# Causal attention between two feed-forward layers: the mask of the transposed scores as constant rows of the matmul operands

## The chip, the cores and the metric

One core of a Trainium2 chip. The metric is device time in microseconds of one launch, median of three runs.

## The reference, cut to what matters

Sixteen sequences of 256 tokens and 128 channels go through half a feed-forward layer, causal attention with 16 heads of 8 channels, and half a feed-forward layer again. The change is in the attention.

```python
x = x + 0.5 * ffn(layernorm(x))          # (16, 256, 128); weights and activations quantized in blocks of 16
A = einsum('bhqd,bhkd->bhqk', Q, K) / SCALE
A = where(tril(ones((t, t))), A, -inf)   # t = 256: two halves of 128 tokens
A = softmax(A)
x = x + (einsum('bhqk,bhkd->bhqd', A, V) @ Wo + bo)
x = x + 0.5 * ffn(layernorm(x))
```

## The kernel before

Each attention batch is one turn of a software pipeline, unrolled four times; its neighbours in time are the last turns of the first feed-forward layer and the first of the second. Q and K are split into three bf16 parts and stacked by DMA into `q_stack` and `k_stack`, 72 rows of products, three rows for the negative row maximum, and 52 constant rows that add a causal mask. The scores are computed twice. `scores` (S0 to S11) makes them query by key with the mask rows, and VectorE reduces each 128x512 bank to row maxima. The maxima are transposed, copied by ScalarE into `nmT` and put by DMA into three rows of `q_stack`; `scores_T` (ST0 to ST11) then makes the scores key by query over 75 rows, ScalarE writes their exponentials to `probs`, GpSimd (`mask`) sets the diagonal blocks of `probs` to zero above the diagonal, and TensorE multiplies `probs` by the values (`attend`). ST0 of a batch waits for the DMA of its maxima; every engine runs its steps in the fixed order `ATT_ORDER`.

Of the kernel before, what the change touches and what calls it, by code (L numbers as in the profile page):

```python
# [8 lines left out]
BF16 = mybir.dt.bfloat16  # L9
I16 = mybir.dt.int16  # L10
ALU = mybir.AluOpType
# [3 lines left out]
P = 128  # L15
T = 256
NT = T // P
H = 16
D = 8
BLOCK = 16  # L20
HG = 4
GROUPS = H // HG
CHUNKS = 3 * GROUPS
PARTS = 3
QROWS = PARTS * PARTS * D
SROWS = QROWS + PARTS
MASK_RUN = 5
MASK_ROWS = -(-T // MASK_RUN)
MASK_POWER = 25
ROWS = SROWS + MASK_ROWS  # L30
VW = 32
SLOT = VW // 2
# [60 lines left out]
ATT_UNROLL = 4  # L93
# [115 lines left out]
def wait_apart(eng, semaphore, n, passed):  # L209


    eng.wait_ge(semaphore, n)
    if not isinstance(n, int):
        eng.sem_inc(passed, 1)
# [67 lines left out]
def macaron_kernel(nc, X, Wq, Wk, Wv, Wo, bo, Wg, Wu, Wd, out):  # L282
# [14 lines left out]
    with ctx:  # L297
        def sb(name, shape, dt=F32, home=ctx):
            return home.enter_context(nc.sbuf_tensor(name, shape, dt))

        def sem(name):
            return ctx.enter_context(nc.semaphore(name))
# [3 lines left out]
        ident = sb("ident", [P, P])  # L306
        ident_bf = sb("ident_bf", [P, P], BF16)
        zeros_bf = sb("zeros_bf", [P, HG, P], BF16)
        mask_q, mask_k = sb("mask_q", [MASK_ROWS, T], BF16), sb("mask_k", [MASK_ROWS, T], BF16)
        ones = sb("ones", [PARTS, T], BF16)  # L310
        half_power = sb("half_power", [P, NT])
        minus_one = sb("minus_one", [P, NT])
# [43 lines left out]
        probs = sb("probs", [P, CHUNKS, 512])  # L356
# [76 lines left out]
        parts1_ready, parts2_ready, parts3_ready = (  # L433
            sem("parts1_ready"), sem("parts2_ready"), sem("parts3_ready"))
        parts_stored, stacks_loaded, bias_added = sem("parts_stored"), sem("stacks_loaded"), sem("bias_added")
        nm_step, nm_loaded, masked, inv_ready = sem("nm_step"), sem("nm_loaded"), sem("masked"), sem("inv_ready")
        stored = sem("stored")

        last_step, last_ready, last_filled, last_x = sem("last_step"), sem("last_ready"), sem("last_filled"), sem("last_x")
# [17 lines left out]
        def _(sp):  # L457
# [25 lines left out]
            for stack, rows, ready, steps in ((q_stack, mask_q, mask_q_ready, MASK_RUN + 1), (k_stack, mask_k, mask_k_ready, MASK_RUN + 2)):  # L483
                sp.wait_ge(ready, steps)
                sp.dma_start(stack[SROWS:ROWS, :, :, :].rearrange("p s h t -> p (s h) t"),
                             rows[:, :].unsqueeze(1).to_broadcast([MASK_ROWS, ATT_UNROLL * H, T])).then_inc(masks_stacked, 16)

            def stack(b, s, it):

# [38 lines left out]
        def _(pool):  # L528
# [100 lines left out]
                pool.wait_ge(aln.out_ready, NT * (b + 1))  # L629
                nc.gpsimd.tensor_tensor(x_all[:, b, :, :], x_all[:, b, :, :], bias2[:, :, :], ALU.add).then_inc(bias_added, 1)  # L630

            def mask(c):

                r = c % 3
                heads, stride = (2, T) if r < 2 else (HG, P)

                def f(b, s, it):
                    wait_apart(pool, taken["ST"], CHUNKS * b + c + 1, passed_pool)
                    v = probs[:, c, :].rearrange("p (h q) -> p h q", q=stride)[:, :, 0:P]
                    nc.gpsimd.affine_select(out=v, in_=v, compare_op=ALU.is_ge, fill=0.0, base=0,  # L640
                                            pattern=[[0, heads], [1, P]], channel_multiplier=-1).then_inc(masked, 1)
                return f


            ffn1, ffn2 = ffn(0, ffn1_ps), ffn(NB, ffn2_ps)
            ffn1.peeled([0, 1])
            nc.gpsimd.memset(mask_q[:, :], 0.0).then_inc(mask_q_ready, 1)
            nc.gpsimd.memset(mask_k[:, :], 0.0).then_inc(mask_k_ready, 1)
            for n in range(MASK_RUN):
                pool.wait_ge(mask_q_ready, n + 1)  # L650
                nc.gpsimd.affine_select(out=mask_q[:, :], in_=mask_q[:, :], compare_op=ALU.not_equal, fill=2.0 ** (-MASK_POWER * n),
                                        base=n, pattern=[[-1, T]], channel_multiplier=MASK_RUN).then_inc(mask_q_ready, 1)
                pool.wait_ge(mask_k_ready, n + 1)
                nc.gpsimd.affine_select(out=mask_k[:, :], in_=mask_k[:, :], compare_op=ALU.not_equal, fill=-2.0 ** (MASK_POWER * n + 1),
                                        base=n, pattern=[[-1, T]], channel_multiplier=MASK_RUN).then_inc(mask_k_ready, 1)
            pool.wait_ge(mask_k_ready, MASK_RUN + 1)
            nc.gpsimd.affine_select(out=mask_k[:, :], in_=mask_k[:, :], compare_op=ALU.is_ge, fill=-2.0 ** (MASK_POWER * MASK_RUN + 1),
                                    base=MASK_RUN - 1, pattern=[[-1, T]], channel_multiplier=MASK_RUN).then_inc(mask_k_ready, 1)
            ffn1.peeled([2, 3])
            pool.wait_ge(v_cleared, 16)  # L660
            nc.gpsimd.memset(v_slots(0, ATT_UNROLL)[:, :, :, D:D + 1], 1.0).then_inc(consts, 1)
# [6 lines left out]
                        wqkvo[:, n, :].rearrange("c (g i p d) -> c g p i d", p=2, i=HG, d=D)[:, :, half]).then_inc(wqk_ready, 1)  # L668
            pool.wait_ge(bias_loaded, 16 * NT)
            pool_steps = {"lnE": lambda b, s, it: inverse_std(aln, b), "sE": lambda b, s, it: inverse_std(gln, b), "third": third_parts, "bias": bias}  # L670
            pool_steps.update({f"ST{c}": mask(c) for c in range(CHUNKS)})
            all_phases(pool, ffn1, Pipeline(ATT_ORDER, ATT_LAG, ATT_UNROLL, NB, pool_steps), ffn2, {}, 4)

        @block.scalar
# [474 lines left out]
        def _(pe):  # L1149
# [153 lines left out]
            def scores(c):  # L1303

                j, h0, n = (0, 4 * c, 4) if c < 4 else (1, 2 * (c - 4), 2)
                keys = P * (j + 1)

                def f(b, s, it):
                    ps, done = bank_for(f"S{c}", b, it)
                    if c == 0 and first(b, 1):  # L1310
                        pe.wait_ge(ones_stacked, 16)
                        pe.wait_ge(masks_stacked, 16 * 2)
                    if c == 0:
                        pe.wait_ge(stacks_loaded, 16 * N_LOADED * (b + 1))
                    for h in range(n):
                        last = nc.tensor.matmul(ps[:, keys * h:keys * h + keys], q_stack[0:ROWS, s, h0 + h, P * j:P * j + P],  # L1316
                                                k_stack[0:ROWS, s, h0 + h, 0:keys], start=True, stop=True)
                    last.then_inc(done, 1)
                return f

# [10 lines left out]
            def scores_T(c):  # L1331


                g, r = c // 3, c % 3

                def f(b, s, it):
                    if in_tail(c, b):
                        bank = TAIL_BANKS[TAIL.index((b, c))]
                        name, n = scores_taken_before(bank, b, c)
                        pe.wait_ge(taken[name], n)  # L1340
                        ps, done = att_ps[bank], filled["ST"]
                    else:
                        ps, done = bank_for(f"ST{c}", b, it)
                    if c == 0:
                        pe.wait_ge(nm_loaded, 16 * (b + 1))
                    heads, k0, q0 = (range(2 * r, 2 * r + 2), 0, 0) if r < 2 else (range(HG), P, P)
                    w = T - q0
                    for n, h in enumerate(heads):
                        last = nc.tensor.matmul(ps[:, w * n:w * n + w], k_stack[0:SROWS, s, HG * g + h, k0:k0 + P],  # L1349
                                                q_stack[0:SROWS, s, HG * g + h, q0:T], start=True, stop=True)  # L1350
                    last.then_inc(done, 1)
                return f

            def attend(g):

                pair, half = g // 2, g % 2

                def window(s, j, i):

                    head = 2 * HG * pair + 2 * i + half  # L1360
                    at = VW * head + (0 if half else SLOT)
                    return v_stack[:, s, j, at:at + VW]

                def f(b, s, it):
                    ps = att_ps[AV_BANK]
                    if half == 0:
                        if g == 0 and first(b, 1):
                            pe.wait_ge(x_ready, NB)
                        else:
                            pe.wait_ge(taken["AV"], PAIRS * b + pair)  # L1370
                    if g == 0:
                        pe.wait_ge(taken["v"], b + 1)
                    pe.wait_ge(masked, CHUNKS * b + 3 * g + 3)
                    slot = 3 * g
                    for h in range(HG):
                        nc.tensor.matmul(ps[VW * h:VW * h + VW, 0:T], window(s, 0, h),  # L1376
                                         probs[:, slot + h // 2, T * (h % 2):T * (h % 2) + T], start=(half == 0), stop=False,
                                         skip_group_check=True)
                    for h in range(HG):
                        last = nc.tensor.matmul(ps[VW * h:VW * h + VW, P:T], window(s, 1, h),  # L1380
                                                probs[:, slot + 2, P * h:P * h + P], start=False, stop=(half == 1),
                                                skip_group_check=True)
                    last.then_inc(filled["AV"], 1)
                return f
# [57 lines left out]
```

## Time and profile before

| | before |
|---|---|
| time, median of 3 runs (lowest, highest) | 476.3 us (476.04, 479.55) |
| span of the profiled execution | 474.9 us |
| TensorE busy | 398.1 us (84%), 3510 matmuls |
| VectorE busy | 417.4 us (88%) |
| ScalarE busy | 318.4 us (67%) |
| GpSimd busy | 261.4 us (55%) |
| GpSimd selections on `probs`, L640 | 90.5 us, 192 of 485 ns |
| `scores_T` matmuls, L1349 | 512, mean 250 ns |
| `scores` matmuls, L1316 | 512, mean 246 ns |
| granted TensorE clock, 40 slices of 11.9 us | 0.9 to full in 39, 0.7 in the one from 344 to 356 us (0.50 in the window from 340 to 345 us) |
| chain that ended last | PE 29%, issue 24%, DVE 19%, ACT 11%, DMA 10%, POOL 5% |

Busy time of TensorE counts matmuls whose modelled ends overlap, so the distance between their starts is the better price. The chain is the list of pieces, each released by the one before it, that leads to the last instruction; "issue" in it is time that waited for nothing the profile shows.

### The profile page before, as it was taken

The numbers are of one execution on the slowest core, as the hardware profiler recorded it, in microseconds if no ns is written. First come the engines' busy times: TensorE is split into PE (matmuls) and PEld (weight loads), VectorE is DVE, ScalarE is ACT, GpSimd is POOL, SyncE is SP. The second block draws the span as 40 slices with busy tenths as digits, with TensorE's granted clock in tenths as the row PEclk, the third lists the DMA queues.
The fourth block names the chain that finished last, engine by engine and source line by source line (L and its number), as shares of the span: only waits on it lengthen the run. The fifth ranks groups of instructions, "written<-read, shape, count | busy, mean of one in ns | idle before, by whom it ended". The sixth has DMA issues, their size and how long they took to land.

```text
span 474.9 us, 12583 instructions
## 1 busy us (share of the span) xinstructions
PE 398.1 (84%) x3510; PEld 287.8 (61%) x3518; DVE 417.4 (88%) x1132; ACT 318.4 (67%) x861; POOL 261.4 (55%) x494
## 2 busy tenths in 40 slices
PE   1769888988977999899889988889998768888886
PEld 0336566756764677676667666666554456656665
DVE  4999999999889989989888988888757999999994
ACT  4677888887634777777767777766762466666743
POOL 6565666564425767767667776655750443333331
PEclk9998999999999999999999999999799999999999
DMA  7887000002554554455444455540000000000001
GB/s 218 242 132 134 5 0 0 2 0 82 141 138 127 150 150 130 126 150 145 125 122 130 131 134 149 129 126 4 3 1 2 1 24 12 22 22 22 22 16 40
DMA packets 38441, 39.32 MB, mean 83 GB/s; under 512 B 1789, under 2 KB 35453, under 8 KB 36093
## 3 DMA queue, kind: packets, MB, share of 16 engines
q1 hardware_dynamic: 38397, 38.79, 31.3%
q8 instruction: 21, 0.34, 0.3%
q14 instruction: 23, 0.19, 0.1%
HBM read 21.91 MB, written 10.49 MB: 68 GB/s over the span
## 4 chain that ended last, share of the span: by engine, by line
PE 29%; issue 24%; DVE 19%; ACT 11%; DMA 10%; POOL 5%; ACTq 1%; POOLq 0%; DVEq 0%; SPq 0%
DMA q_stack<-nmT 10%; PE bank L1349 5%; PE bank L1376 5%; ACT probs L811 4%; PE bank L1316 3%; PE bank L1293 2%; PE bank L1380 2%; PE bank L1203 2%; DVE f_h L1042 2%; ACT hq_magic L688 2%; POOL hq_out L564 2%; DVE hq_normed L899 2%; PE bank L1154 2%; PE bank L1406 2%; PE bank L1204 2%
## 5 line engine op out<-in xcount | busy, mean ns | idle before, releaser
L1086 DVE TENSOR_REDUCE nm<-bank 128x2 f32<-128x512 f32 (+1 forms) x192 | 126.6, 682 | 21.2 <-PE bank L1316 18.7
L811 ACT ACTIVATE probs<-bank 128x512 f32<-128x512 f32 x192 | 109.4, 607 | 41.7 <-PE bank L1349 40.9
L640 POOL TENSOR_SCALAR_AFFINE_SELECT probs<-probs 128x256 f32<-128x256 f32 (+1 forms) x192 | 90.5, 485 | 62.3 <-ACT probs L811 59.9
L1349 PE MATMUL bank<-q_stack,k_stack 75*128 75x256 bf16 (+1 forms) x512 | 74.6, 250 | 16.3 <-DMA q_stack<-nmT 9.6
L1316 PE MATMUL bank<-k_stack,q_stack 127*128 127x256 bf16 (+1 forms) x512 | 73.2, 246 | 1.5 <-DVE nm L1086 1.5
L1349 PEld LDWEIGHTS bank<-q_stack,k_stack 75*128 75x128 bf16 x512 | 37.6, 98 | 35.8 <-ACT probs L811 14.7
L1203 PE MATMUL bank<-wguT,f_xT 128*128 128x352 f32 x128 | 52.4, 492 | 6.2 <-ACT f_xT L734 4.0
L1234 PE MATMUL bank<-wdT,f_hT 128*128 128x128 f32 (+1 forms) x384 | 53.4, 275 | 1.4 <-ACT f_hT L752 1.4
L1234 PEld LDWEIGHTS bank<-wdT,f_hT 128*128 128x128 f32 (+1 forms) x384 | 49.9, 192 | 6.5 <-issue 0.9
L741 ACT ACTIVATE f_silu<-bank 128x352 f32<-128x352 f32 x64 | 29.2, 456 | 30.6 <-PE bank L1204 30.4
L1204 PE MATMUL bank<-wguT,f_xT 128*128 128x352 f32 x128 | 48.7, 463 | 0.0
L564 POOL TENSOR_TENSOR hq_out<-hq_grid,hq_scale 128x352 f32<-128x352 bf16 x32 | 25.2, 790 | 42.7 <-DVE hq_exps L908 35.8
L558 POOL TENSOR_TENSOR xq_out<-xq_grid,xq_scale 128x256 f32<-128x256 bf16 x32 | 24.4, 762 | 42.0 <-DVE xq_grid L922 42.0
L1316 PEld LDWEIGHTS bank<-k_stack,q_stack 127*128 127x128 bf16 x512 | 40.1, 97 | 7.5 <-DVE nm L1086 3.3
L1376 PE MATMUL bank<-probs,v_stack 128*32 128x256 f32 x512 | 41.6, 397 | 0.0
L1190 PE MATMUL bank<-ident,xq_out 128*128 128x128 f32 x64 | 13.9, 300 | 28.6 <-POOL xq_out L558 27.7
L1225 PE MATMUL bank<-ident,hq_out 128*128 128x128 f32 (+1 forms) x192 | 32.0, 276 | 3.5 <-ACT f_hT L752 3.3
L1042 DVE TENSOR_TENSOR f_h<-f_silu,bank 128x352 f32<-128x352 f32 x64 | 32.4, 514 | 1.9 <-ACT f_silu L741 1.8
L1203 PEld LDWEIGHTS bank<-wguT,f_xT 128*128 128x128 f32 x128 | 21.5, 192 | 19.5 <-ACT f_xT L734 13.9
L1204 PEld LDWEIGHTS bank<-wguT,f_xT 128*128 128x128 f32 x128 | 24.7, 193 | 13.8 <-issue 0.5
L1154 PE MATMUL bank<-zeros_bf 128*128 128x512 bf16 x77 | 20.9, 413 | 11.5 <-DVE w_normed L899 10.6
L1190 PEld LDWEIGHTS bank<-ident,xq_out 128*128 128x128 f32 x64 | 6.7, 143 | 38.1 <-POOL xq_out L558 28.8
(152 smaller groups left out, 925.4 us busy)
## 6 DMA issues: line engine op xcount, KB each, us to landing
q_stack<-q_parts SPq DMA_DIRECT2D x16, 576.0 KB
k_stack<-k_parts SPq DMA_DIRECT2D x16, 576.0 KB
q_parts<-qk_parts SPq DMA_DIRECT2D x16, 192.0 KB, 2.1
k_parts<-qk_parts SPq DMA_DIRECT2D x16, 192.0 KB, 2.4
v_stack<-zeros_bf SPq DMA_DIRECT2D x1, 2048.0 KB, 10.5
k_parts<-qk_parts SPq DMA_DIRECT2D x16, 128.0 KB, 2.3
out_dram<-x_all SPq DMA_DIRECT2D x15, 128.0 KB, 1.8
q_stack<-mask_q SPq DMA_DIRECT2D x1, 1664.0 KB
```

The lines of the kernel that those rows point to most:

```text
L564: nc.gpsimd.tensor_tensor(hquant.out[:, s, I * j:I * j + I].rearrange("p (n k) -> p n k", k=BLOCK), hquant.grid[:, s, I * j:I * j + I].rea ...
L640: nc.gpsimd.affine_select(out=v, in_=v, compare_op=ALU.is_ge, fill=0.0, base=0, pattern=[[0, heads], [1, P]], channel_multiplier=-1).then_ ...
L811: nc.scalar.activation(probs[:, c, :], ps[:, :], ACT.Exp, scale=SCALE).then_inc(done, 1)
L1042: nc.vector.tensor_tensor(f_h[:, j, :], f_silu[:, j, :], ps.up[j][:, 0:I], ALU.mult).then_inc(h_ready[j], 1)
L1086: nc.vector.tensor_reduce(nm[:, j, h0:h0 + n], ps[:, :].rearrange("p (h k) -> p h k", h=n), AX_X, ALU.max, negate=True).then_inc(done, 1)
L1203: nc.tensor.matmul(ps.gate[j][:, 0:I], x, wguT[:, 0, :], start=True, stop=True)
L1204: nc.tensor.matmul(ps.up[j][:, 0:I], x, wguT[:, 1, :], start=True, stop=True).then_inc(gu_filled[j], 1)
L1225: last = nc.tensor.transpose(ps.hT[0:k, P * t:P * t + P], hquant.out[:, s, I * j + P * t:I * j + P * t + k], ident[:, :])
L1234: nc.tensor.matmul(out, f_hT[0:k, t, P * j:P * j + P], wdT[0:k, t, :], start=(t == 0), stop=False)
L1316: last = nc.tensor.matmul(ps[:, keys * h:keys * h + keys], q_stack[0:ROWS, s, h0 + h, P * j:P * j + P], k_stack[0:ROWS, s, h0 + h, 0:keys] ...
L1349: last = nc.tensor.matmul(ps[:, w * n:w * n + w], k_stack[0:SROWS, s, HG * g + h, k0:k0 + P], q_stack[0:SROWS, s, HG * g + h, q0:T], start ...
L1376: nc.tensor.matmul(ps[VW * h:VW * h + VW, 0:T], window(s, 0, h), probs[:, slot + h // 2, T * (h % 2):T * (h % 2) + T], start=(half == 0), ...
```

## The change

All 12 exponentials of a batch now come from scores that carry the mask already, so the 192 selections on `probs` are gone and `attend` waits for the exponentials themselves. The mask rows become 43, for one block of 128 keys by 128 queries and repeated for both halves. They may be used on diagonal blocks only, so every matmul over 256 columns is cut into two of 128: the diagonal one takes 118 rows, the other 72 (`scores`) or 75 (`scores_T`). Per batch each of the two functions then has 48 matmuls in place of 32. The columns computed stay the same.

```diff
-MASK_RUN = 5
-MASK_ROWS = -(-T // MASK_RUN)
-MASK_POWER = 25
+MASK_RUN = 3
+MASK_ROWS = -(-P // MASK_RUN)
+MASK_POWER, MASK_KEPT, MASK_SPLIT = 50, 26, 25
...
# GpSimd
-            def mask(c):
...
-                    wait_apart(pool, taken["ST"], CHUNKS * b + c + 1, passed_pool)
-                    v = probs[:, c, :].rearrange("p (h q) -> p h q", q=stride)[:, :, 0:P]
-                    nc.gpsimd.affine_select(out=v, in_=v, compare_op=ALU.is_ge, fill=0.0, base=0,
-                                            pattern=[[0, heads], [1, P]], channel_multiplier=-1).then_inc(masked, 1)
...
-            pool_steps.update({f"ST{c}": mask(c) for c in range(CHUNKS)})
...
# scores
-                        last = nc.tensor.matmul(ps[:, keys * h:keys * h + keys], q_stack[0:ROWS, s, h0 + h, P * j:P * j + P],
-                                                k_stack[0:ROWS, s, h0 + h, 0:keys], start=True, stop=True)
+                        for i in range(j + 1):
+                            rows = ROWS if i == j else QROWS
+                            last = nc.tensor.matmul(ps[:, keys * h + P * i:keys * h + P * i + P], q_stack[0:rows, s, h0 + h, P * j:P * j + P],
+                                                    k_stack[0:rows, s, h0 + h, P * i:P * i + P], start=True, stop=True)
...
# scores_T
-                    heads, k0, q0 = (range(2 * r, 2 * r + 2), 0, 0) if r < 2 else (range(HG), P, P)
-                    w = T - q0
-                    for n, h in enumerate(heads):
-                        last = nc.tensor.matmul(ps[:, w * n:w * n + w], k_stack[0:SROWS, s, HG * g + h, k0:k0 + P],
-                                                q_stack[0:SROWS, s, HG * g + h, q0:T], start=True, stop=True)
+                    heads, i = (range(2 * r, 2 * r + 2), 0) if r < 2 else (range(HG), 1)
+                    blocks = [(h, j) for h in heads for j in range(i, NT)]
+                    for n, (h, j) in enumerate(blocks):
+                        rows = ROWS if i == j else SROWS
+                        last = nc.tensor.matmul(ps[:, P * n:P * n + P], k_stack[0:rows, s, HG * g + h, P * i:P * i + P],
+                                                q_stack[0:rows, s, HG * g + h, P * j:P * j + P], start=True, stop=True)
...
# attend
-                    pe.wait_ge(masked, CHUNKS * b + 3 * g + 3)
+                    pe.wait_ge(taken["ST"], CHUNKS * b + 3 * g + 3)
```

Once per launch GpSimd builds the mask rows with 7 selections in place of 11, and the two DMAs that spread them over the stacks carry 43 rows in place of 52.

## Rows read from the trace of the kernel before

**Rows 1.** Chain that ended last, 240 to 262 us: start us, us, what

```profile
237.07 4.80 DMA q_stack<-nmT
...
250.82 4.12 DMA q_stack<-nmT
...
254.99 0.39 PE bank L1349 x2
```

**Rows 2.** Timeline of TensorE, from 243.9 us: start, us, engine, line, what

```profile
243.91 0.38 PE L1316 MATMUL bank<-k_stack,q_stack 127*128 127x256 bf16 x2
244.12 0.39 PE L1349 MATMUL bank<-q_stack,k_stack 75*128 75x128 bf16 x4
244.35 0.39 PE L1316 MATMUL bank<-k_stack,q_stack 127*128 127x256 bf16 x2
```

**Rows 3.** Line L640, whole span: what the selections waited for, and who waited for them

```profile
  ACT probs L811: 59.9, 77
...
  PEld bank L1376: 0.7, 2
```

More of the change, by code:

```diff
@@ L308, in macaron_kernel @@
         zeros_bf = sb("zeros_bf", [P, HG, P], BF16)
-        mask_q, mask_k = sb("mask_q", [MASK_ROWS, T], BF16), sb("mask_k", [MASK_ROWS, T], BF16)
+        mask_q, mask_k = sb("mask_q", [MASK_ROWS, NT, P], BF16), sb("mask_k", [MASK_ROWS, NT, P], BF16)
         ones = sb("ones", [PARTS, T], BF16)
@@ L435, in macaron_kernel @@
         parts_stored, stacks_loaded, bias_added = sem("parts_stored"), sem("stacks_loaded"), sem("bias_added")
-        nm_step, nm_loaded, masked, inv_ready = sem("nm_step"), sem("nm_loaded"), sem("masked"), sem("inv_ready")
+        nm_step, nm_loaded, inv_ready = sem("nm_step"), sem("nm_loaded"), sem("inv_ready")
         stored = sem("stored")
@@ L485, in _ @@
                 sp.dma_start(stack[SROWS:ROWS, :, :, :].rearrange("p s h t -> p (s h) t"),
-                             rows[:, :].unsqueeze(1).to_broadcast([MASK_ROWS, ATT_UNROLL * H, T])).then_inc(masks_stacked, 16)
+                             rows[:, :, :].rearrange("r j t -> r (j t)").unsqueeze(1).to_broadcast([MASK_ROWS, ATT_UNROLL * H, T])).then_inc(masks_stacked, 16)
             def stack(b, s, it):
@@ L630, in bias @@
                 nc.gpsimd.tensor_tensor(x_all[:, b, :, :], x_all[:, b, :, :], bias2[:, :, :], ALU.add).then_inc(bias_added, 1)
-            def mask(c):
-                r = c % 3
-                heads, stride = (2, T) if r < 2 else (HG, P)
-                def f(b, s, it):
-                    wait_apart(pool, taken["ST"], CHUNKS * b + c + 1, passed_pool)
-                    v = probs[:, c, :].rearrange("p (h q) -> p h q", q=stride)[:, :, 0:P]
-                    nc.gpsimd.affine_select(out=v, in_=v, compare_op=ALU.is_ge, fill=0.0, base=0,
-                                            pattern=[[0, heads], [1, P]], channel_multiplier=-1).then_inc(masked, 1)
-                return f
@@ L645, in _ @@
             ffn1, ffn2 = ffn(0, ffn1_ps), ffn(NB, ffn2_ps)
             ffn1.peeled([0, 1])
-            nc.gpsimd.memset(mask_q[:, :], 0.0).then_inc(mask_q_ready, 1)
-            nc.gpsimd.memset(mask_k[:, :], 0.0).then_inc(mask_k_ready, 1)
+            nc.gpsimd.memset(mask_q[:, :, :], 0.0).then_inc(mask_q_ready, 1)
+            nc.gpsimd.memset(mask_k[:, :, :], 0.0).then_inc(mask_k_ready, 1)
             for n in range(MASK_RUN):
                 pool.wait_ge(mask_q_ready, n + 1)
-                nc.gpsimd.affine_select(out=mask_q[:, :], in_=mask_q[:, :], compare_op=ALU.not_equal, fill=2.0 ** (-MASK_POWER * n),
-                                        base=n, pattern=[[-1, T]], channel_multiplier=MASK_RUN).then_inc(mask_q_ready, 1)
+                nc.gpsimd.affine_select(out=mask_q[:, :, :], in_=mask_q[:, :, :], compare_op=ALU.not_equal, fill=2.0 ** (MASK_SPLIT - MASK_POWER * n),
+                                        base=n, pattern=[[0, NT], [-1, P]], channel_multiplier=MASK_RUN).then_inc(mask_q_ready, 1)
@@ L653, in _ @@
                 pool.wait_ge(mask_k_ready, n + 1)
-                nc.gpsimd.affine_select(out=mask_k[:, :], in_=mask_k[:, :], compare_op=ALU.not_equal, fill=-2.0 ** (MASK_POWER * n + 1),
-                                        base=n, pattern=[[-1, T]], channel_multiplier=MASK_RUN).then_inc(mask_k_ready, 1)
+                nc.gpsimd.affine_select(out=mask_k[:, :, :], in_=mask_k[:, :, :], compare_op=ALU.not_equal, fill=-2.0 ** (MASK_POWER * n - MASK_SPLIT - MASK_KEPT),
+                                        base=n, pattern=[[0, NT], [-1, P]], channel_multiplier=MASK_RUN).then_inc(mask_k_ready, 1)
@@ L656, in _ @@
             pool.wait_ge(mask_k_ready, MASK_RUN + 1)
-            nc.gpsimd.affine_select(out=mask_k[:, :], in_=mask_k[:, :], compare_op=ALU.is_ge, fill=-2.0 ** (MASK_POWER * MASK_RUN + 1),
-                                    base=MASK_RUN - 1, pattern=[[-1, T]], channel_multiplier=MASK_RUN).then_inc(mask_k_ready, 1)
+            nc.gpsimd.affine_select(out=mask_k[:, :, :], in_=mask_k[:, :, :], compare_op=ALU.is_ge, fill=-2.0 ** (MASK_POWER * MASK_RUN - MASK_SPLIT - MASK_KEPT),
+                                    base=MASK_RUN - 1, pattern=[[0, NT], [-1, P]], channel_multiplier=MASK_RUN).then_inc(mask_k_ready, 1)
```

## The prediction

> Where the change acts, the kernel turns once per batch in about 13 us: the DMA that brings the row maxima into q_stack takes 4.12 to 4.80 us, ST0 starts only when it has landed, and TensorE, ScalarE and VectorE work in their fixed orders until the next maxima can be sent, 13.75 and then 13.1 us apart [rows 1]. No selection of GpSimd is on that loop.
>
> What goes away is large but hidden. GpSimd loses 90.5 us of selections, yet over the whole span only 0.7 us of TensorE's waiting was put down to them, while they themselves waited 59.9 us for the exponentials [rows 3]. So the direct gain is 0.7 us at most. Where attention hands over to the second feed-forward layer, GpSimd's order gets shorter by a run of seven selections, but TensorE is busy there without gaps; I put 0.5 us for that, an estimate, and nothing for the shorter building of the mask rows.
>
> What comes in is 512 matmuls and their weight loads. A bank made of four matmuls of 128 columns takes 0.23 us from start to next start, one made of two of 256 columns takes 0.21 us [rows 2], so a cut bank costs up to 0.02 us. There are 16 cut banks in a batch, 256 in all, 5 us if each lay on the path and the difference were more than the timestamps' grain. TensorE is on about half of the loop, and another such pair of banks shows no difference, so I count 0.7 us.
>
> Sum: 476.3 - 0.7 - 0.5 + 0.7 = 475.8 us, no change.
>
> The strongest way to the slower side is that the cut banks cost their full 0.02 us and the stretch of low granted clock near 344 us, 0.50 over 5 us, comes a second time: 5 us plus 2.5 us, 483.8 us. The way to the faster side is that GpSimd's third parts of Q and K, freed of the queue of selections, start the stack transfers sooner and shorten the loop by 0.4 us in each of 14 turns, 470 us.
>
> I predict 475.8 us, with a range of 471.5 to 479; faster by over 1%: 0.19, within 1%: 0.69, slower by over 1%: 0.12.

## The result and the profile after

The change makes the kernel slower by about 55 us.

| | before | after |
|---|---|---|
| time, median of 4 runs each (lowest, highest) | 477.93 us (476.04, 481.46) | 533.05 us (531.8, 534.98) |
| span of the profiled execution | 474.9 us | 533.1 us |
| TensorE busy | 398.1 us | 408.6 us, 4022 matmuls |
| VectorE busy | 417.4 us | 411.7 us |
| ScalarE busy | 318.4 us | 318.1 us |
| GpSimd busy | 261.4 us | 170.9 us |
| mean granted TensorE clock | 0.989 | 0.932 |

The ratio after to before is 1.1177, 95% interval 1.1129 to 1.1224; ratios here leave out runs of a slower state, which the medians include, so the two differ a little. No engine has 55 us more work: TensorE is busy 10.5 us longer, VectorE and ScalarE are no busier than before, and GpSimd has lost its 90.5 us of selections. So the time is new waiting. The page of after, the span in 40 slices of 13.3 us (tenths busy; PEclk is the granted TensorE clock, DMA the mean share of the 16 DMA engines), shows where:

```profile
PE   2769888880001787999899999998899888888886
...
DVE  4999999990002668798788888888885799999995
ACT  4678888860001424777577777777667255666643
...
PEclk9989999997555788999899999999999998999999
DMA  7500000000002554443545444455200000000001
GB/s 216 180 22 20 20 20 22 20 22 20 20 20 82 143 144 111 136 136 108 142 118 138 125 135 132 134 157 138 55 6 2 2 0 22 20 20 20 20 20 41
```

In slices 10 to 12 all engines stand almost still, from 120 to 160 us, in the middle of the hand-over from the first feed-forward layer to attention. And from slice 3 to slice 12 the core moves 20 to 22 GB/s, where the page of before moves 132 and 134 GB/s in slices 3 and 4 and then almost nothing until attention begins:

```profile
DMA  7887000002554554455444455540000000000001
GB/s 218 242 132 134 5 0 0 2 0 82 141 138 127 150 150 130 126 150 145 125 122 130 131 134 149 129 126 4 3 1 2 1 24 12 22 22 22 22 16 40
```

The chain that ended last in after, from 100 to 182 us (start us, us, what), names the one piece that fills the gap:

```profile
118.68 1.17 POOL qk_parts L625
119.85 45.05 SPq L495
164.95 0.58 SPq L495
165.57 4.18 DMA k_parts<-qk_parts
169.77 0.85 SPq L503
```

L495 stores the parts of Q and K of the first attention batch to DRAM. SPq is the sequencer of SyncE, which issues the DMAs. The issue itself hangs; the timeline of SyncE in after (start, duration, line, what) has the store of Q's parts at 53.29 us, where before it took 0.40 us:

```profile
19.82 73.92 SPq L485 DMA_DIRECT2D k_stack<-mask_k  x1
111.61 53.29 SPq L495 DMA_DIRECT2D q_parts<-qk_parts  x1
164.95 1.14 SPq L495 DMA_DIRECT2D k_parts<-qk_parts  x2
```

The same lines of before:

```profile
19.39 14.35 SPq L485 DMA_DIRECT2D k_stack<-mask_k  x1
112.00 0.40 SPq L495 DMA_DIRECT2D q_parts<-qk_parts  x1
112.44 1.05 SPq L495 DMA_DIRECT2D k_parts<-qk_parts  x2
```

What is in the way is the pair of transfers of L485, which spread the mask rows over the stacks once per launch. They carry less than before: 1376 KB each in place of 1664 KB. But they are slow. One window of before and one of after, while nothing else of size moves (stretch in us and its length; busy of PE, PEld, DVE, ACT, POOL; PEclk; DMA share; GB/s), show it, before first:

```profile
34.00:40.00 6.00, 4.41 (x13) 3.01 (x14) 5.79 (x17) 3.77 (x16) 3.56 (x5) 0.72 0.83 135
```

```profile
60.00:110.00 50.00, 43.20 (x247) 32.01 (x249) 48.49 (x139) 41.29 (x145) 29.89 (x48) 1.00 0.07 20
```

A share of 0.83 of 16 engines is about 13 engines; 0.07 is about one. 2 x 1376 KB are 2.82 MB, and at 20 GB/s they take 141 us: begun before 25 us, they end near 165 us, where the stall ends.

The other engines stop because the buffer that the stores read comes free only when they have landed, and every engine works in a fixed order. ScalarE, which writes the next batch's parts into `qk_parts`, waited 59.8 us in all for the stores; TensorE waited behind it:

```profile
L767 ACT CAST qk_parts<-bank 128x512 bf16<-128x512 f32 x16 | 9.4, 585 | 66.1 <-DMA k_parts<-qk_parts 59.8
```

Since a batch of attention starts from these stores, all of it moves. The first scores, which also wait for the mask rows themselves, start at 193.9 us in place of 137.3 us. The mask rows had landed near 165 us, so it is the held stores that set this start; but even with the stores on time the first scores would have had to wait for the mask rows, 28 us as an estimate (165 less 137 us). The first transfer of the row maxima starts at 148.84 us before and at 205.46 us after, 56.6 us later; the distances after it are about those of [rows 1]. The start of the stack loads (L503) has moved by 54.5 us, from 115.2 to 169.8 us. Another 2 us come between there and the first row maxima, beside a granted TensorE clock of 0.59 from 165 to 180 us after TensorE had stood still; by the last transfer of the row maxima (338.6 and 398.3 us) the distance is 59.7 us, and at the end of the span 58.2 us.

### The profile page after: what moved, and what is told of

Its sections match the earlier page's. It is cut to its first block, busy times and chain, and to the rows that moved or that the text cites. A ratio compares the mean times of both kernels' runs of the same rounds, so it can differ in the third digit from the quotient of the medians.

```text
span 533.1 us, 13214 instructions
## 1 busy us (share of the span) xinstructions
PE 408.6 (77%) x4022; PEld 308.9 (58%) x4030; DVE 411.7 (77%) x1132; ACT 318.1 (60%) x861; POOL 170.9 (32%) x298
## 4 chain that ended last, share of the span: by engine, by line
PE 31%; issue 20%; DVE 17%; ACT 9%; SPq 9%; DMA 8%; POOL 4%; ACTq 1%; POOLq 0%; DVEq 0%
SPq L495 9%; PE bank L1338 6%; DMA q_stack<-nmT 5%; PE bank L1365 5%; PE bank L1304 4%; ACT probs L797 3%; PE bank L1279 2%; PE bank L1369 2%; PE bank L1395 2%; POOL hq_out L564 2%; PE bank L1189 2%; ACT hq_magic L674 2%; DVE f_h L1028 2%; DVE hq_normed L885 2%; PE bank L1220 1%
## 5 line engine op out<-in xcount | busy, mean ns | idle before, releaser
L1338 PE MATMUL bank<-q_stack,k_stack 118*128 118x128 bf16 (+1 forms) x768 | 75.8, 222 | 13.4 <-ACT probs L797 6.7
L1304 PE MATMUL bank<-k_stack,q_stack 118*128 118x128 bf16 (+1 forms) x768 | 75.3, 221 | 1.5 <-DVE nm L1072 1.5
L1338 PEld LDWEIGHTS bank<-q_stack,k_stack 118*128 118x128 bf16 (+1 forms) x768 | 50.7, 99 | 29.2 <-ACT probs L797 11.6
L1189 PE MATMUL bank<-wguT,f_xT 128*128 128x352 f32 x128 | 53.5, 500 | 5.9 <-ACT f_xT L720 3.8
L1304 PEld LDWEIGHTS bank<-k_stack,q_stack 118*128 118x128 bf16 (+1 forms) x768 | 52.0, 99 | 4.6 <-DVE nm L1072 2.7
L1063 DVE TENSOR_TENSOR qk_rest<-bank,qk_parts 128x512 f32<-128x512 f32 x16 | 10.9, 681 | 54.0 <-ACT qk_parts L767 53.2
L1286 PE MATMUL bank<-wqkvo,a_xT 128*128 128x128 f32 x64 | 11.5, 305 | 53.3 <-DVE qk_rest L1063 53.3
L1190 PE MATMUL bank<-wguT,f_xT 128*128 128x352 f32 x128 | 50.7, 480 | 0.0
L767 ACT CAST qk_parts<-bank 128x512 bf16<-128x512 f32 x16 | 9.4, 585 | 66.1 <-DMA k_parts<-qk_parts 59.8
L1286 PEld LDWEIGHTS bank<-wqkvo,a_xT 128*128 128x128 f32 x64 | 8.9, 201 | 54.0 <-DVE qk_rest L1063 54.0
L544 POOL TENSOR_TENSOR aln_mean_neg<-aln_mv,minus_one 128x2 f32<-128x2 f32 x16 | 3.5, 220 | 100.0 <-DVE aln_var_eps L923 100.0
```

Of the source, the lines that this page charges most:

```text
L1189: nc.tensor.matmul(ps.gate[j][:, 0:I], x, wguT[:, 0, :], start=True, stop=True)
L1190: nc.tensor.matmul(ps.up[j][:, 0:I], x, wguT[:, 1, :], start=True, stop=True).then_inc(gu_filled[j], 1)
L1304: last = nc.tensor.matmul(ps[:, keys * h + P * i:keys * h + P * i + P], q_stack[0:rows, s, h0 + h, P * j:P * j + P], k_stack[0:rows, s, h0 ...
L1338: last = nc.tensor.matmul(ps[:, P * n:P * n + P], k_stack[0:rows, s, HG * g + h, P * i:P * i + P], q_stack[0:rows, s, HG * g + h, P * j:P ...
```

## The experiments

**Mask transfers of 32 and 11 rows.** The kernel after, with each transfer cut in two:

```diff
-                sp.dma_start(stack[SROWS:ROWS, ...], rows[:, :, :]...).then_inc(masks_stacked, 16)
+                for lo, hi in ((0, 32), (32, 43)):
+                    sp.dma_start(stack[SROWS + lo:SROWS + hi, ...], rows[lo:hi, :, :]...).then_inc(masks_stacked, 16)
...
-                        pe.wait_ge(masks_stacked, 16 * 2)
+                        pe.wait_ge(masks_stacked, 16 * 2 * 2)
```

> The kernel after, with one edit: each of the two transfers that spread the 43 mask rows over the stacks is sent as two, of 32 and of 11 rows; same bytes, same semaphore. Theory (transfer): after took 55 us more because a transfer of 43 rows runs on a single DMA engine; the trace of after shows 20 GB/s from about 30 to 165 us, in which the first store of the parts of Q and K (issued at 111.6 us) is held until 165 us. With 32 and 11 rows the two transfers move at over 100 GB/s and end before 60 us, no wait of 50 us is left, and the time is 474 to 479 us. Rival (matmuls): the cut matmuls and the lower granted clock (0.932 against 0.989) cost the 55 us; then this kernel stays at 525 us or more.

It took 481.46 us (median of 12 runs, 478.12 to 485.41), beside 478.37 us for the kernel before on the same chip (23 runs); the ratio is 1.0048, 95% interval 1.001 to 1.0086. Its page has the old shape again, the mask rows moved by slice 4:

```profile
PE   1768888988787999979998999998898779888886
...
DMA  7998000003454544544444544550000000000001
GB/s 226 234 111 96 7 0 1 1 0 89 135 139 120 146 121 134 138 139 120 127 124 137 146 118 131 147 148 5 4 1 2 1 13 23 22 22 22 22 13 43
```

So the transfers are the cause of the 55 us, and the matmuls are not; the lower clock went away with them. The median is 2.5 us above the range that was expected.

**The kernel before, with transfers of 43 and 9 rows.** Nothing else of the change is in it: its 52 rows, its uncut matmuls and GpSimd's selections stay.

```diff
+                for lo, hi in ((0, 43), (43, 52)):
+                    sp.dma_start(stack[SROWS + lo:SROWS + hi, ...], rows[lo:hi, :]...).then_inc(masks_stacked, 16)
```

> The kernel before, with one edit: each of its two mask transfers of 52 rows is sent as one of 43 rows and one of 9; selections of GpSimd and uncut matmuls stay. Theory (transfer): the 43 rows, 2.82 MB for both stacks, run at 20 GB/s for about 141 us, until about 165 us, and hold the stores of Q and K as in after: 525 to 540 us. Rival (matmuls): the transfer is harmless while the feed-forward layer runs, and the time stays within 474 to 480 us.

It took 534.98 us (one run), as much as the kernel after. Its timeline of SyncE and its windows show the same slow transfers, on one engine, and its chain from 100 to 175 us the same wait, here already at the issue of the last mask transfer:

```profile
16.25 76.89 SPq L487 DMA_DIRECT2D q_stack<-mask_q  x2
93.19 73.02 SPq L487 DMA_DIRECT2D k_stack<-mask_k  x2
```

```profile
120.00:160.00 40.00, 1.55 (x14) 1.36 (x13) 0.64 (x4) 0.00 (x0) 0.43 (x1) 0.56 0.07 20
```

```profile
94.86 71.36 SPq L487
```

A piece of 43 rows in each transfer, put into the kernel before, is enough for the whole slowdown.

**46 mask rows.** The kernel after, with three more rows that are zero in `q_stack`, sent whole:

```diff
-MASK_ROWS = -(-P // MASK_RUN)
+MASK_ROWS = -(-P // MASK_RUN) + 3
```

> The kernel after with 46 mask rows in place of 43, the three added ones zero in q_stack and so without effect; transfers whole. It moves 7% more bytes and its diagonal matmuls take 121 rows. Theory (transfer), in the form that the count of engines follows from what divides the row count (46 = 2 x 23): two engines share it, about 1.5 MB each at 20 GB/s or 75 us, 40 GB/s in all, done near 97 us and so before the first store at 111.6 us: the stall is gone, 474 to 480 us. Rival 1: a transfer of so many rows or of this form is slow whatever the count: 150 us of transfer, 535 to 545 us. Rival 2 (matmuls): 525 us or more.

It took 477.77 us (one run). Its window from 60 to 90 us has the share of about two engines and twice the rate:

```profile
60.00:90.00 30.00, 25.58 (x155) 19.51 (x155) 28.59 (x83) 25.36 (x90) 19.84 (x29) 1.00 0.14 40
```

2 x 1472 KB at 40 GB/s are 75 us, and the slice from 95 to 107 us is the last with this traffic on its page. The timeline of SyncE has the first store of Q's parts at its usual 0.39 us:

```profile
20.68 42.34 SPq L485 DMA_DIRECT2D k_stack<-mask_k  x1
112.49 0.39 SPq L495 DMA_DIRECT2D q_parts<-qk_parts  x1
```

More bytes, about half the time, no stall. The form of the access is that of the kernel after, and the slow one of the experiment above had the form of the kernel before, so what counts is the number of rows and not that form: 43 rows move at 20 GB/s, 46 at 40 and 52 at 135. A transfer at 40 GB/s in place of 135 costs nothing that this one run shows, as it is done before the stores at 112 us.

**Split transfers, and the selections put back.** The 32 and 11 rows of the first run, with GpSimd's 192 selections and the wait of `attend` for them as in the kernel before:

```diff
+            pool_steps.update({f"ST{c}": mask(c) for c in range(CHUNKS)})
...
-                    pe.wait_ge(taken["ST"], CHUNKS * b + 3 * g + 3)
+                    pe.wait_ge(masked, CHUNKS * b + 3 * g + 3)
```

> The kernel after with the mask transfers split into 32 and 11 rows as in the first run, and GpSimd's 192 selections on probs put back, although the mask rows make them needless; attend waits for them again. It has every cost of the change and not its gain. Against the first run it shows what removing the selections is worth. If they were hidden, as 0.7 us of TensorE waiting in the kernel before says, it is within 1.5 us of the first run; if they held up the loop or shared something with the other engines, it is 3 us or more above. Against the kernel before it shows what the 512 added matmuls cost: at most 5 us if a cut bank costs 0.02 us, about 0 if nothing.

It took 479.99 us (median of 10 runs, 475.87 to 484.38), ratio to the kernel before 1.0026, interval 0.9978 to 1.0073. Its groups by line show the selections at work again, as long as ever and waiting for the exponentials:

```profile
L642 POOL TENSOR_SCALAR_AFFINE_SELECT probs<-probs 128x256 f32<-128x256 f32 (+1 forms) x192 | 90.9, 487 | 65.4 <-ACT probs L813 63.3 <-issue 0.4
```

With them the time is not higher than without them (479.99 against 481.46 us, within the 1.5 us expected for hidden selections, and the intervals of both ratios to the kernel before overlap). Removing 90 us of GpSimd's work gained nothing that these runs can tell from zero.

## Why the prediction was wrong

The prediction was 475.8 us, no change, within 471.5 to 479 us; the kernel took 533.05 us against 477.93 us. Its dearest case on the slower side was 483.8 us.

**The step that failed was the one that gave the mask rows no price.** It put nothing for their shorter building, and for their transfer it had no term at all: 43 rows in place of 52, spread over the operands by two DMAs once per launch, were taken to cost no more. But with the row count the rate fell. With 52 rows the trace shows a share of 0.83 of the 16 engines and 135 GB/s, with 43 rows a share of 0.07 and 20 GB/s. Moving 2.82 MB at that rate lasts until about 165 us, and the first stores of Q and K, ready at 112 us, sat 53.29 us in their issue behind it. This is the main cause of the measured outcome, some 55 us, shown from both sides: with the transfers of the changed kernel cut into 32 and 11 rows the time is 481.46 us, and the kernel before with each of its transfers cut into 43 and 9 rows takes 534.98 us.

The Trainium skill, "DMA: Bandwidth & Descriptors", section "Why a DMA increments its semaphore by 16 and not by 1", states that a transfer uses the largest count of DMA engines up to 16 that divides the slowest dimension of both access patterns. By that rule 52 rows run on 13 engines, 43, a prime, on one, and 46 on two. The traces agree with all three: shares of 0.83, 0.07 and 0.14 of 16 engines. With 46 mask rows, three of them without effect, the changed kernel took 477.77 us, although its transfers carry 7% more bytes than with 43.

**The selections were hidden: held.** The prediction said that GpSimd's 90.5 us of selections were worth 0.7 us at most on TensorE's side, and 0.5 us where attention hands over to the second layer. With the slow transfers cut into 32 and 11 rows, the changed kernel took 481.46 us without the selections and 479.99 us with them, so nothing was gained that the spread of 7 to 9 us between runs would show. The terms of 0.7 and 0.5 us are too small to be confirmed one by one.

**The added matmuls cost little: held in kind, and the size is open.** The prediction counted 0.7 us for 512 more matmuls. A cut bank is a 128x512 tile of scores whose matmuls over 256 columns are now two of 128 each. TensorE takes it in about the time of a whole one: the chains of both kernels, at full clock (start us, us, what), first before, with two matmuls of 256 columns, then after, with four of 128:

```profile
244.07 0.22 PE bank L1316 x2
```

```profile
248.27 0.23 PE bank L1304 x4
```

With the transfers cut into 32 and 11 rows, what is left of the change costs 0.48% (interval 0.10 to 0.86%), about 2.3 us of 476.3, where the prediction added up a gain of 0.5 us. A price of 0.01 us for each of the 256 cut banks would make 2.6 us. That this is where it comes from is argued, not shown: the clock differs too (a mean of 0.984 over these 12 runs, 0.990 over the 23 of the kernel before), and with the selections put back the cost is 0.26% with an interval that includes nothing (-0.22 to 0.73%).

**The lower clock is in the main a consequence, but low stretches did come more than once.** The prediction's case on the slower side was that the stretch of low clock, 0.50 from 340 to 345 us, comes a second time, for 2.5 us. (Its 483.8 us starts from the 476.3 us of the kernel before, and not from the forecast.) The kernel before has a second one already: its granted clock is 0.72 from 34 to 40 us, where its page reads 0.8 from 36 to 47 us, and the slice that reads 0.7 is the one from 332 to 344 us. After the change the mean fell from 0.989 to 0.932, mostly in and just behind the stall: 0.57 from 120 to 160 us, with TensorE busy for 0.95 us of 40, and 0.59 from 165 to 180 us. The kernel before with a 43-row transfer, which has no cut matmul, has a mean of 0.939. Away from the stall the kernel after has further short stretches, one of them 0.51 from 263 to 266 us, with TensorE busy throughout. The chain there has cut banks at 0.43 us in place of 0.22, in a turn of the loop whose transfer of the row maxima was long too:

```profile
255.07 5.88 DMA q_stack<-nmT
...
263.76 0.43 PE bank L1304 x4
264.19 0.43 PE bank L1338 x4
```

From this transfer to the next it took 16.44 us, the longest distance of all (13.70 us at the same place before). This is most of the 3.1 us by which the delay grew from the first to the last transfer of the maxima.

**The loop of the batches was read rightly in its pace, and only in part in its path.** The prediction said that each turn waits for the DMA that brings in the row maxima, and no selection is on the way. The pace stayed: a transfer of the maxima every 12 to 16 us, with most distances near 13. (The 13.1 us of the prediction is the distance between two landings of that DMA; from start to start that turn is 13.75 us and the next 12.97.) But this DMA makes up 10% of the chain before and 5% of the chain after. It is 9 to 11% in each of the three kernels with the selections (before, before with 43-row transfers, and the changed kernel with 32 and 11 rows and the selections back), and 2 to 8% in the three without them (after, with 32 and 11 rows, with 46 rows). So in part of the turns the chain now runs past that wait. With one trace of each kernel, that the missing selections are the reason is suggested and not shown.

## What to carry to other kernels

When a change alters the size of the outermost dimension of a DMA, price that DMA anew, however few bytes it moves and however early it runs: look for the largest divisor of the row count up to 16. The prime number 43 left one engine with all the work, and padding or a cut into two transfers mended it (43 rows: 533 us; 46 rows: 478 us; 32 and 11 rows: 481 us).
A one-time transfer can stop the kernel before anybody needs its data, through the transfers that are issued behind it. Here the mask rows were needed from 137 us on, but the store behind them was ready at 112 us. Compare the transfer's end with both.
Work of an engine that waits for another engine and keeps nobody waiting, here 90 us, gained nothing that could be measured when it was removed. A change made for it should be checked for what it moves elsewhere.

## What the runs showed of the hardware that had not been expected

- One DMA engine moved rows of 512 bytes within SBUF at 20 GB/s, two at 40 GB/s, but 13 at only 135 GB/s, 10.4 GB/s each. With that many engines the rate does not grow in proportion to their number. The counts of engines are read from the shares of 0.07, 0.14 and 0.83 of 16.
- A store that is issued behind a backlog on a single engine waits in the issue: 53.29 us at L495 in place of 0.40 us, and with it every later transfer of SyncE. The second of the two transfers of mask rows itself held SyncE for 73.92 us (14.35 us with 52 rows). An estimate from the rate: one transfer of 1.41 MB at 20 GB/s takes 70 us, and the two held issues returned at 93.7 and 164.9 us, 71 us apart, so each returned about when one slow transfer had drained. Which limit of the queue this is, no run here shows.
- While TensorE stood idle, from 130 to 165 us, its granted clock was 0.50, the lower of its levels of 1.2 and 2.4 GHz. Around the return of work at 171 us it was 0.59 (165 to 180 us), and then 0.83 (180 to 200 us).
